# The experts' up product with its operands exchanged and its weights streamed

**Profile.** One profiled execution on the slowest core, in us unless ns is written; L12 is line 12 of the kernel. 1 busy time (PEld: TensorE's weight loads), 2 busy tenths in 40 slices (PEclk: granted clock), 3 DMA queues, 4 the chain that ended last, 5 costly groups with the idle time before them and its releaser, 6 DMA issues.

```text
span 2085.0 us, 20497 instructions
## 1 busy us (share of the span) xinstructions
PE 1637.8 (79%) x5491; PEld 829.4 (40%) x5492; DVE 1250.6 (60%) x1856; ACT 889.9 (43%) x1598; POOL 1004.1 (48%) x431
## 2 busy tenths in 40 slices
PE   6486788778787787776649999859999999999800
PEld 2121222213122221311216766536666666676500
DVE  3398898888988888788944344313333333333255
ACT  4576667765677656765413433211222212212100
POOL 0698888889888889888921222200000000000065
PEclk9698988979899898997878999979999999999955
DMA  4643435354342644435228110010110101101034
GB/s 122 135 103 96 106 79 132 80 132 105 97 106 57 136 93 113 105 87 130 51 101 305 40 41 25 35 58 31 33 33 30 35 30 33 33 30 33 27 117 122
DMA packets 105433, 169.86 MB, mean 81 GB/s; under 512 B 14625, under 2 KB 53265, under 8 KB 105249
## 3 DMA queue, kind: packets, MB, share of 16 engines
q1 hardware_dynamic: 99232, 152.44, 28.5%
q0 software_dynamic: 6144, 16.79, 2.6%
HBM read 127.76 MB, written 41.42 MB: 81 GB/s over the span
## 4 chain that ended last, share of the span: by engine, by line
PE 47%; POOL 27%; DVE 10%; issue 8%; ACT 4%; DMA 2%; SPq 1%; another core or an unknown queue 0%; DVEq 0%; POOLq 0%; ACTq 0%
POOL X L424 15%; PE psA L1447 13%; PE psP L1464 12%; PE psP L1372 5%; PE psH L1381 5%; POOL X L437 5%; DVE psH L952 4%; PE psH L1455 3%; PE psP L1334 3%; DVE X L963 2%; POOL ud L409 2%; POOL spe L406 1%; POOL spr L407 1%; POOL ud L412 1%; DVE X L952 1%
## 5 line engine op out<-in xcount | busy, mean ns | idle before, releaser
L424 POOL TENSOR_TENSOR X<-rep,B 128x2048 f32<-128x2048 f32 x128 | 576.7, 4524 | 100.2 <-DMA rep<-ud_dram 65.3
L1323 PE MATMUL psA<-X,gsum 128*32 128x512 f32 x1024 | 339.2, 659 | 207.1 <-DVE X L963 189.8
L790 ACT ACTIVATE psH<-rep,A_q 128x512 f32<-128x512 f32 x512 | 350.0, 689 | 170.0 <-DVE X L963 158.3
L492 POOL DMA_INDIRECT gat<-eo_dram,slots x64 | 62.7, 979 | 666.3 <-DVE slots L1197 645.7
L952 DVE TENSOR_TENSOR_SCAN psH<-psH,X 128x512 f32<-128x512 f32 x192 | 233.1, 1220 | 86.6 <-POOL X L424 81.0
L1447 PE MATMUL psA<-ew_s,nTb 128*128 x576 | 268.4, 609 | 0.8 <-ACT nTb L872 0.8
L952 DVE TENSOR_TENSOR_SCAN psH<-psH,carry,X 128x512 f32<-128x512 f32 x192 | 243.9, 1278 | 34.4 <-POOL X L424 33.1
L1464 PE MATMUL psP<-ew_s,hT 128*128 x1152 | 262.2, 381 | 2.6 <-ACT hT L878 2.6
L963 DVE TENSOR_TENSOR X<-psH,C 128x512 f32<-128x512 f32 x384 | 257.7, 671 | 0.0
L1464 PEld LDWEIGHTS psP<-ew_s,hT 128*128 128x128 f32 x1152 | 220.0, 191 | 63.4 <-issue 36.8
L1323 PEld LDWEIGHTS psA<-X,gsum 128*32 128x32 f32 x1024 | 46.2, 113 | 481.4 <-DVE X L963 405.9
(11 more groups left out here) (176 smaller groups left out, 1898.6 us busy)
## 6 DMA issues: line engine op xcount, KB each, us to landing
rep<-ud_dram SPq DMA_DIRECT2D x128, 512.0 KB, 8.7
ud_dram<-ud SPq DMA_DIRECT2D x32, 512.0 KB, 2.6
ew_s<-in_L_ffn_ew_dram SPq DMA_DIRECT2D x16, 1024.0 KB
xb<-rows_dram SPq DMA_DIRECT2D x72, 128.0 KB, 2.0
eo_dram<-eo SPq DMA_DIRECT2D x72, 128.0 KB, 1.7
B<-bc_dram SPq DMA_DIRECT2D x128, 64.0 KB, 6.4
C<-bc_dram SPq DMA_DIRECT2D x128, 64.0 KB, 7.3
out_dram<-fin SPq DMA_DIRECT2D x8, 512.0 KB
```

Source lines behind the costliest of these rows:

```text
L424: nc.gpsimd.tensor_tensor(X[:, Q % NX], rep[:, g % 2, 1], B4[:, f:f + 1, :].broadcast_to([P, NR, TC]), ALU.mult).then_inc(bx_ready, 1)
L790: nc.scalar.activation(psH[:, r, :], rep[:, g % 2, 0, r, :], ACT.Exp, scale=A_q[:, c, r, f:f + 1]).then_inc(dA_ready, 1)
L1323: ins = nc.tensor.matmul(psA[r * GJ:(r + 1) * GJ, g % 2, :], gsum[:], X[:, Q % NX, r, :], start=False, stop=(f == NF - 1), skip_group_chec ...
```

**Timings so far.**

| what | before |
|---|---|
| time, median of 3 runs | 2076.21 us (2075.1 to 2077.81) |
| the profiled execution | 2086.76 us, span 2085.0 us |
| TensorE matmul busy | 1637.8 us (79%) |
| TensorE weight load busy | 829.4 us (40%) |
| VectorE, ScalarE, GpSimd busy | 1250.6, 889.9, 1004.1 us |
| mean granted TensorE clock | 0.889 of full speed |
| experts' stage, 1500 to 1600 us of the span | TensorE busy 100.00 of 100.00 us at a granted clock of 1.00, weight load 69.09, VectorE 35.03, ScalarE 20.81; DMA engines busy 0.10, 31 GB/s |
| slice of the span with the bulk load of 16 x 1 MB of expert weights | 305 GB/s |

**Reference program.**

```python
# D, H, O, E, TOPK = 256, 1024, 256, 8, 2; flat is 4096 x 256
normed = hidden * rsqrt(mean(hidden ** 2) + 1e-08) * norm_weight
shared = maximum(normed @ sw1 + sb1, 0) @ sw2 + sb2
scores, idx = top_k(sigmoid(flat @ router_w.T), TOPK)
w = scores / (sum(scores) + 1e-06)             # comb holds w at idx
h = maximum(einsum('td,edh->teh', flat, ew1) + eb1, 0)
eo = einsum('teh,eho->teo', h, ew2) + eb2
out = shared + einsum('teo,te->to', eo, comb)
```

**Patch.** The up product is computed transposed: slices of 128 x 128 of the expert's up weights are the stationary operand, and the transposed rows are the moving one, 128 columns in each pass. Its result has the hidden dimension on the partitions, so the copy and the eight transposes go. It lies in two PSUM banks for each parity, and bias and relu are done in halves. The up weights are no longer held for all experts; each block's 1 MB is loaded into one of two buffers. The order on TensorE is up(i+1), rows_T(i+2), down(i). The number of blocks is no longer rounded up to an even one: 71, not 72.

```diff
-    NBLK += NBLK % 2
...
-        ew1_s = sb("ew1_s", [P, E, DC, H])
+        ew1_s = sb("ew1_s", [P, 2, DC, H])
...
@@ SyncE
-                sp.dma_start(ew1_s[:, e], ew1[e].rearrange("(c p) n -> p c n", p=P)).then_inc(s_w3, 16)
...
+            def load_up(i, par):
+                e = sp.value_load(block_exp[0:1, ds(i, 1)], min_val=0, max_val=E - 1)
+                after(sp, A_done, i * 2 - 2 if not isinstance(i, int) or i >= 2 else 0)
+                sp.dma_start(ew1_s[:, par:par + 1], up_rows[:, ds(e, 1)]).then_inc(up_here[par], 16)
+            for i in range(2):
+                load_up(i, i)
...
             def one_pass(t):
                 for par in range(2):
-                    sp.wait_ge(T_done, t * 2 + (par + 1))
-                    load_block(t * 2 + (par + 2), par)
-                    store_block(t * 2 + par, par)
+                    i = t * 2 + par
+                    load_up(i + 3, 1 - par)
+                    sp.wait_ge(T_done, i + 3)
+                    load_block(i + 4, par)
+                    store_block(i, par)
@@ ScalarE
             def relu(i, par):
-                act.wait_ge(hb_ready, i + 1)
-                nc.scalar.activation(hT[:, par], hT[:, par], ACT.Relu).then_inc(hr_ready, 1)
+                for a in range(2):
+                    part = hT[:, par, a * (HC // 2):(a + 1) * (HC // 2), :]
+                    act.wait_ge(hb_ready, i * 2 + (a + 1))
+                    nc.scalar.activation(part, part, ACT.Relu).then_inc(hr_ready, 1)
@@ VectorE
-            def copy_h(i, par):
-                dve.wait_ge(A_done, i + 1)
-                nc.vector.tensor_copy(hs[:, par, :].rearrange("p (a n) -> p a n", a=2), psA[:]).then_inc(hs_ready, 1)
...
+            def add_b1(i, par):
+                e = dve.value_load(block_exp[0:1, ds(i, 1)], min_val=0, max_val=E - 1)
+                for a in range(2):
+                    dve.wait_ge(A_done, i * 2 + (a + 1))
+                    bias = vecs[:, ds(e * HC + (vec_at["eb1"] + a * (HC // 2)), HC // 2)]
+                    nc.vector.tensor_tensor(hT[:, par, a * (HC // 2):(a + 1) * (HC // 2), :],
+                                            psH[:, 2 * par + a, :].rearrange("p (c t) -> p c t", t=P),
+                                            bias.unsqueeze(2).broadcast_to([P, HC // 2, P]),
+                                            ALU.add).then_inc(hb_ready, 1)
@@ TensorE
-            pe.wait_ge(s_w3, 2 * E * 16)
+            pe.wait_ge(s_w3, E * 16)
...
-            def expert_up(i, par):
-                e = pe.value_load(block_exp[0:1, ds(i, 1)], min_val=0, max_val=E - 1)
+            def expert_up(i, par, turn):
                 pe.wait_ge(nTb_ready, i + 1)
-                after(pe, hs_ready, i)
+                pe.wait_ge(up_here[par], turn * 16 + 16)
                 for a in range(2):
-                    for d in range(DC):
-                        ins = nc.tensor.matmul(psA[:, a, :], nTb[:, par, d, :], ew1_s[:, e, d, a * TC:(a + 1) * TC],
-                                               start=(d == 0), stop=(d == DC - 1))
-                ins.then_inc(A_done, 1)
-
-            def hidden_T(i, par):
-                pe.wait_ge(hs_ready, i + 1)
-                after(pe, hb_ready, i)
-                for m in range(HC):
-                    ins = nc.tensor.transpose(psY[:, m // 4, (m % 4) * P:(m % 4 + 1) * P],
-                                              hs[:, par, m * P:(m + 1) * P], ident[:])
-                ins.then_inc(HT_done, 1)
+                    if not isinstance(i, int) or i >= 2:
+                        pe.wait_ge(hb_ready, i * 2 + (a - 3))
+                    for j in range(HC // 2):
+                        m = a * (HC // 2) + j
+                        for d in range(DC):
+                            ins = nc.tensor.matmul(psH[:, 2 * par + a, j * P:(j + 1) * P],
+                                                   ew1_s[:, par, d, m * P:(m + 1) * P], nTb[:, par, d, :],
+                                                   start=(d == 0), stop=(d == DC - 1))
+                    ins.then_inc(A_done, 1)
...
             def one_pass(t):
                 for par in range(2):
                     i = t * 2 + par
-                    hidden_T(i, par)
-                    expert_up(i + 1, 1 - par)
+                    expert_up(i + 1, 1 - par, t + par)
+                    rows_T(i + 2, par, t + 1)
                     expert_down(i, par)
-                    rows_T(i + 2, par, t + 1)
```

More of the change, by code:

```diff
@@ L214, in build @@
         nTb = sb("nTb", [P, 2, DC, P])
-        hs = sb("hs", [P, 2, H])
         hT = sb("hT", [P, 2, HC, P])
@@ L299, in build @@
         s_eb2 = sem("s_eb2")
+        up_here = [sem(f"up_here{i}") for i in range(2)]
         xb_here = [sem(f"xb_here{i}") for i in range(2)]
@@ L303, in build @@
         A_done = sem("A_done")
-        hs_ready = sem("hs_ready")
-        HT_done = sem("HT_done")
         hb_ready = sem("hb_ready")
@@ L383, in stage3_over @@
             for i in range(2):
-                eng.wait_ge(eo_out[i], 16 * (NBLK // 2))
+                eng.wait_ge(eo_out[i], 16 * ((NBLK + 1 - i) // 2))
         FRONT = 4
@@ L600, in _ @@
             sp.wait_ge(table_ready, 1)
+            up_rows = ew1.rearrange("e (c p) n -> p e c n", p=P)
+            def load_up(i, par):
[4 more added lines that the diff above has]
+                load_up(i, i)
             with sp.Fori(0, E) as e:
@@ L615, in store_block @@
                 sp.dma_start(eo_dram[ds(i * P, P), :], eo[:, par, :]).then_inc(eo_out[par], 16)
+            assert NBLK % 2 == 1 and NBLK >= 9
             for i in range(2):
                 load_block(i, i)
+            for i in range(2):
+                sp.wait_ge(T_done, i + 1)
+                load_block(i + 2, i)
+            load_up(2, 0)
             def one_pass(t):
                 for par in range(2):
-                    sp.wait_ge(T_done, t * 2 + (par + 1))
-                    load_block(t * 2 + (par + 2), par)
-                    store_block(t * 2 + par, par)
+                    i = t * 2 + par
[3 more added lines that the diff above has]
+                    store_block(i, par)
             one_pass(0)
-            with sp.Fori(1, NBLK // 2 - 1) as t:
+            with sp.Fori(1, NBLK // 2 - 2) as t:
                 one_pass(t)
-            for par in range(2):
-                store_block(NBLK - 2 + par, par)
+            load_up(NBLK - 2, 1)
+            sp.wait_ge(T_done, NBLK - 2)
+            load_block(NBLK - 1, 0)
+            store_block(NBLK - 5, 0)
+            load_up(NBLK - 1, 0)
+            for i in range(NBLK - 4, NBLK):
+                store_block(i, i % 2)
             def one_pass(b):
@@ L876, in relu @@
             def relu(i, par):
-                act.wait_ge(hb_ready, i + 1)
-                nc.scalar.activation(hT[:, par], hT[:, par], ACT.Relu).then_inc(hr_ready, 1)
+                for a in range(2):
+                    part = hT[:, par, a * (HC // 2):(a + 1) * (HC // 2), :]
+                    act.wait_ge(hb_ready, i * 2 + (a + 1))
+                    nc.scalar.activation(part, part, ACT.Relu).then_inc(hr_ready, 1)
             for i in range(2):
                 scale_rows(i, i)
+            relu(0, 0)
             def one_pass(t):
                 for par in range(2):
-                    relu(t * 2 + par, par)
+                    relu(t * 2 + (par + 1), 1 - par)
                     scale_rows(t * 2 + (par + 2), par)
@@ L889, in _ @@
                 one_pass(t)
-            for par in range(2):
-                relu(NBLK - 2 + par, par)
+            relu(NBLK - 2, 1)
+            scale_rows(NBLK - 1, 0)
+            relu(NBLK - 1, 0)
             def one_pass(b):
@@ L1157, in _, with add_b2 @@
             dve.wait_ge(s_eb2, 16)
-            def copy_h(i, par):
-                dve.wait_ge(A_done, i + 1)
-                nc.vector.tensor_copy(hs[:, par, :].rearrange("p (a n) -> p a n", a=2), psA[:]).then_inc(hs_ready, 1)
[L1163 to L1169, removed]
+            def add_b1(i, par):
[7 more added lines that the diff above has]
+                                            ALU.add).then_inc(hb_ready, 1)
+            def add_b2(i, par, turn):
+                e = dve.value_load(block_exp[0:1, ds(i, 1)], min_val=0, max_val=E - 1)
                 dve.wait_ge(B_done, i + 1)
@@ L1172, in add_b2 @@
                 nc.vector.tensor_tensor(eo[:, par, :], psP[:, 1, 0:O], eb2_s[:, e, :], ALU.add).then_inc(eo_ready, 1)
[L1174 to L1181, removed]
+            add_b1(0, 0)
             def one_pass(t):
                 for par in range(2):
-                    block3(t * 2 + par, par, t)
+                    add_b1(t * 2 + (par + 1), 1 - par)
+                    add_b2(t * 2 + par, par, t)
             one_pass(0)
@@ L1188, in _ @@
                 one_pass(t)
-            for par in range(2):
-                block3(NBLK - 2 + par, par, NBLK // 2 - 1, last=(par == 1))
+            add_b1(NBLK - 2, 1)
```

(33 more changed lines are left out.)

**Outcome.** The kernel now needs 3.8% less time.

The changed kernel takes 1997.61 us (1994.91 to 2002.27) against 2076.39 us (2075.1 to 2077.81): a ratio of 0.9619, 95% interval 0.9604 to 0.9634, or 79 us less.

What follows compares the result with a forecast made beforehand. TensorE was taken to bound the experts' stage: 71 blocks of 7.5 us against 72 of 8.17 save 57 us, the last down product 4 more, early weight loads return some 3; predicted 2018 us, range 1992 to 2054.

Steps and rivals of the forecast that it cites:

- The change takes the 0.97 us out: Experts' stage, each block: the eight hidden transposes' 0.97 us of the 8.17 us period leaves TensorE.
- TensorE is busy in every microsecond: Experts' stage from 1377 us on: TensorE bounds the steady stretch at granted clock 1.00, blocks repeating every 8.17 us.
- The price of a pair: Up product: each 128x128 weight load with its 128-column pass costs 0.119 us, so 32 pairs take 3.8 us.
- the moving columns would not set the pace: Up product: a 128-column pass needs about 0.107 us, so the weight load, at 0.119 us, may set the pace.
- The strongest way to slower: Up product: 0.191 us loads do not overlap neighbours; up product 6.1 us, period 9.8, kernel about 2183; slower overall given 0.11.
- The ends of the stage: Last down product follows its neighbour directly, 4 us less; two weight loads queued ahead of first rows return some 3 us.
- The weight stream: Each block's 1 MB of up weights has 11 us to land, needs 3.4 us at 305 GB/s, so should hide.

**Why the prediction was right in its number and incomplete in its reason.**

**The main cause.** The experts' stage is paced by TensorE, and its block went from 8.170 to 7.245 us. Two things did that together: the eight hidden transposes left TensorE, and the next rows' transposes moved ahead of the down product, with their load issued further ahead. Neither gives the result alone. With seven of the eight transposes taken out of the kernel before and nothing else changed, it took 2077.4 us, as long as before: the up product then waited 0.69 us for the scaled rows. With the changed kernel's row transposes put back behind the down product it took 2076.1 us, all of the gain lost. With the kernel before given only the earlier row transposes and loads, and all its hidden transposes kept, it took 2061.1 us. With these and one hidden transpose of eight, 2022.0 us.

**The sum, as measured.** From the table of blocks to the last output addition the stage lost 77.7 us of the 79. By starts, from the third up product to the last it took 69 x 8.170 = 563.7 us before and 68 x 7.245 = 492.7 after, 71.1 less. From the first row transposes to the third up product it was 18.1 and 13.9 us, 4.1 less. From the last up product to the end it was 16.2 and 11.8, 4.4 less: the last down product waits less, and at a granted clock of 1.00 instead of 0.68. The first row transposes came 21.9 us after the table of blocks instead of 20.0, 1.9 more. The 71.1 us in steps, taken in this order: the earlier rows alone 68 x 0.187 = 13 us, from there to the changed block 68 x (7.983 - 7.245) = 50 us, and one block fewer 8 us. In another order the steps are worth other amounts, as the two runs without any gain show. The count of blocks was not tried by itself, nor were bias and relu in halves.

**"The change takes the 0.97 us out."** The forecast took the 0.97 us between the start of the hidden transposes and the next up product as pure TensorE time, because TensorE was busy in all of the 100 us of a steady stretch. This step was incomplete. With the rows ready earlier the eight transposes take 0.87 us and the up product 3.43 instead of 3.53; the other 0.19 us came of waiting. What the up product waited for is a chain from the row transposes over the scaling on ScalarE. It takes 1.18 us, and it took just that in the kernel before, where the transposes of 0.22 and 0.87 us fitted inside it. So taking the transposes out leaves the period at 8.170 us, as the run with seven of them out showed. The forecast never asked what they covered. It came out right because the change also moves that chain under the down product; for a forecast that gave the new order no part in the gain, this was luck.

**"TensorE is busy in every microsecond."** Not quite: the earlier rows alone gave 0.19 us a block with TensorE at 100.00 of 100.00 us both times. A matmul's end is modelled in the trace, and small waits vanish in it. In the kernel before, the row of weight loads showed a gap of 0.16 us ahead of the up product, and with the earlier rows none. The Trainium skill, Perfetto Trace Analysis, section Identifying the Most-Contended Engine, calls the matmul busy share no good measure of how close a kernel is to the roofline, and asks for the share of peak arithmetic and the weight load's busy share instead. The trace agrees as far as the matmul share goes, 100% at 8.170 and at 7.983 us; the weight load's share, 69.1 and 69.7% there and 94.2% in the changed kernel, hardly shows the small wait either.

**The price of a pair.** A pair is one weight load of the up product with its pass. The forecast took 0.119 us for it from the row of the router's weight loads, with 0.113 us of the hidden transposes as a second sign, and chose the higher. It is 0.112 us: 3.57 us for 32, not 3.8. The router did not run at 0.119 either. Its first load goes ahead, 0.21 us before its pass, so that the row of loads is longer than the work; its 16 passes take 1319.75 - 1318.04 = 1.71 us by starts, 0.107 us each:

```profile
1318.04 1.85 PE L1406 MATMUL psA<-rwT,nT 128*128 128x8 f32 x16
1319.75 1.96 PE L1372 MATMUL psP<-nT,sw_s 128*128 128x512 f32 x4
```

The forecast wrote 7.5 us a block and 531 us for 71 of them. 71 x 7.5 is 532.5; 531 is 7.48 each. Against 71 x 7.245 = 514.4 us this is 17 of the 20 us by which the forecast of 2018 us was too high. That the moving columns would not set the pace was right: with 64 instead of 128 of them the up product still took 3.52 us. The Trainium skill, TensorE: Matmul & The Clock Gate, section LDWEIGHTS (loading the stationary operand), gives a load's time in ns as its columns over 1.2; by that an estimate for 128 columns is 107 ns. The trace agrees in the pace of loads, 107 ns in the router and 110 to 112 in the up product; the record of a single load lasts some 190.

**The strongest way to slower.** Loads of 0.191 us that would not overlap, 2183 us: it did not happen. The loads last some 190 ns in the trace and follow each other every 112, beside matmuls.

**The ends of the stage.** The forecast gave 4 us for the last down product and took back 3 us for the two weight loads queued ahead of the first rows. 4.4 and 1.9 us were measured; that the loads cause the 1.9 was not tried.

**The weight stream.** Hidden, as forecast: 4.9 us to land in a slot of 11, and 1997.5 us with the stream left out.

**What to carry to other kernels.**

Before work is credited with its own time, look for what runs under it: the slot of the hidden transposes was also the latency of the next block's rows, and taking it out alone only turned it into a wait. An order that starts a short chain over another engine ahead of a long product hides it, but its loads must then be issued earlier too: with seven hidden transposes out, moving the row transposes without the load cost 49 us. A modelled busy of 100% can still hold a fifth of a microsecond a block, so look at the weight-load row for gaps and compare starts. A row of records that starts ahead of its work gives too long a time for one: take the spacing of starts there too.

**What was not expected of the hardware.**

A pair of float32 weight load and pass costs about the same 0.11 us with 8, 64 and 128 moving columns (0.107, 0.110 and 0.112 us). So turning a product from 8 passes of 512 columns (3.43 us without a wait) to 32 of 128 (3.57 us) costs 0.14 us here, 4%, and going on to 64 columns saved only 0.05 us.

The granted clock at the start of the stage differed between kernels: two up products took 8.48 us with 128 columns, at a granted clock of 0.85, and 13.76 us with 64, at 0.50, after the same idle time of some 31 us. Why it stayed low longer was not tried.
